# A vision tower on eight cores: the second embedding part on ScalarE's DMA queue, the first norm's result transposed uncentred, the second row maximum subtracted by TensorE

**Trace summary.** The page is one execution under the profiler, slowest core; times in us unless marked ns, Lnnn a source line. Parts: engine busy times, 40 slices in busy tenths (PEclk is TensorE's granted clock), DMA queues, the critical chain, the costliest instruction groups (busy, mean ns, idle before and its releaser), DMA issues.

```text
span 59.0 us, 1232 instructions; the slowest of 8 cores (57.1 to 59.0 us)
## 1 busy us (share of the span) xinstructions
PE 52.4 (89%) x393; PEld 38.1 (65%) x393; DVE 24.8 (42%) x66; ACT 24.6 (42%) x41; POOL 39.5 (67%) x28
## 2 busy tenths in 40 slices
PE   0997996998899999798999999999999999999900
PEld 0315243684599875565866666669697987999800
DVE  1000004377489588863170368875124402350020
ACT  0000193007154979939891572178063560240000
POOL 4940000031999796999999999999999999900000
PEclk9999999999999999999999988888899999999999
DMA  0399999999999997999999999941000000000002
GB/s 0 69 333 125 264 269 324 325 345 331 333 327 303 324 347 258 336 308 289 297 272 356 317 347 336 361 189 44 0 0 0 0 11 0 0 0 0 0 0 51
DMA packets 3921, 11.49 MB, mean 195 GB/s; under 512 B 609, under 2 KB 1154, under 8 KB 3916
## 3 DMA queue, kind: packets, MB, share of 16 engines
q1 hardware_dynamic: 3680, 11.16, 59.9%
q10 hardware_dynamic: 236, 0.26, 2.0%
HBM read 11.35 MB, written 0.08 MB: 194 GB/s over the span
## 4 chain that ended last, share of the span: by engine, by line
PE 64%; DVE 11%; DMA 9%; issue 6%; ACT 1%; POOL 1%; ACTq 1%; DVEq 1%; POOLq 0%
DMA rows<-in_rows 9%; PE ps L624 7%; PE ps L625 7%; PE ps L629 7%; PE ps L455 6%; PE ps L457 6%; PE ps L456 6%; PE ps L642 4%; PE ps L516 3%; PE ps L652 3%; PE ps L526 2%; PE ps L451 2%; PE ps L546 2%; DVE row_max L747 2%; PE ps L586 2%
## 5 line engine op out<-in xcount | busy, mean ns | idle before, releaser
L851 POOL TENSOR_TENSOR wide_lo<-raw,wide_hi 128x1024 fp32r<-128x1024 f32 x15 | 35.2, 2373 | 0.9 <-ACT wide_hi L371 0.9
L371 ACT ACTIVATE wide_hi<-raw 128x1024 fp32r<-128x1024 f32 x15 | 15.6, 1051 | 5.4 <-DMA raw<-in_wide 4.8
L846 POOL TENSOR_TENSOR rstd<-veps,neg_half 74x1 f32<-74x1 f32 x3 | 1.6, 546 | 10.4 <-DVE veps L706 8.6
L451 PE MATMUL ps<-zeros 128*128 128x512 bf16 x20 | 7.2, 477 | 1.6 <-DVE zeros L693 1.6
L455 PE MATMUL ps<-wide_hi,hid_t_hi 128*74 128x256 f32 x28 | 8.1, 290 | 0.0
L456 PE MATMUL ps<-wide_lo,hid_t_hi 128*74 128x256 f32 x28 | 7.9, 283 | 0.0
L457 PE MATMUL ps<-wide_hi,hid_t_lo 128*74 128x256 f32 x28 | 7.9, 283 | 0.0
L624 PE MATMUL ps<-wide_hi,x2t_hi 128*74 128x512 f32 x16 | 6.9, 429 | 0.0
L625 PE MATMUL ps<-wide_lo,x2t_hi 128*74 128x512 f32 x16 | 6.6, 416 | 0.0
L822 DVE TENSOR_TENSOR hid_t_lo<-ps,hid_t_hi 128x296 fp32r<-128x296 f32 x7 | 3.2, 465 | 7.8 <-ACT hid_t_hi L432 7.8
L432 ACT ACTIVATE hid_t_hi<-ps 128x296 fp32r<-128x296 f32 x7 | 2.8, 417 | 8.0 <-PE ps L642 8.0
(11 more groups left out here) (98 smaller groups left out, 72.6 us busy)
## 6 DMA issues: line engine op xcount, KB each, us to landing
raw<-in_wide SPq DMA_DIRECT2D x16, 512.0 KB, 16.8
w_qk<-in_w_qk SPq DMA_DIRECT2D x1, 768.0 KB, 8.7
embed_in<-in_embed SPq DMA_DIRECT2D x2, 336.0 KB, 4.8
w_v<-in_w_v SPq DMA_DIRECT2D x1, 512.0 KB, 12.9
embed_in<-in_embed SPq DMA_DIRECT2D x2, 168.0 KB, 6.4
w_o<-in_w_o SPq DMA_DIRECT2D x1, 256.0 KB, 11.7
gam_bet<-in_gam_bet ACTq DMA_DIRECT2D x1, 128.0 KB, 6.4
const<-in_const SPq DMA_DIRECT2D x1, 69.5 KB, 6.9
```

The costliest lines, as they stand in the source:

```text
L371: act.activation(wide[0][:, i % SPLIT], raw[:, i % RAW], ACT.Copy).then_inc(wide_hi, 1)
L451: pe.matmul(ps[:, bank, :], zeros[:, 0:P], zeros[:], start=True, stop=True)
L851: pool.tensor_tensor(wide[1][:, i % SPLIT], raw[:, i % RAW], f32(wide[0][:, i % SPLIT]), ALU.subtract).then_inc(wide_lo, 1)
```

**Old kernel.**

- time, median of 3 runs: 60.49 us (60.31 to 60.51)
- the profiled execution's own time: 60.55 us
- its span on the slowest core (core 7): 59.0 us
- spans of the eight cores: 57.1 to 59.0 us
- TensorE busy: 52.4 us (89%)
- VectorE, ScalarE, GpSimd busy: 24.8, 24.6, 39.5 us
- of the chain that ended last: TensorE: 64%
- of it: VectorE, DMA, issue: 11%, 9%, 6%

**Task.**

```python
def tok(x):                       # 768 -> 256, then a layer norm with gamma and beta
    h = concatenate([cls, patchify(x) @ W + b]) + pos_embedding
    return (h - mean(h)) * rsqrt(var(h) + 1e-5) * gamma + beta

def attn(x):                      # 16 heads of 16; x is layernorm(h)
    q = x @ Wq
    short = softmax(q @ k_s.T / 4 + decay_bias) @ v_s
    long = softmax(q @ k_l.T / 4) @ v_l
    return (a * short + (1 - a) * long) @ Wo        # a = sigmoid(mix_weight)

def ffn(x):                       # 32 experts of 128; x is layernorm(h)
    gates = sigmoid(x @ expert_sel.T), all but the 4 largest set to 0
    return sum over e of (relu(x @ keys[e]) * gates[:, e]) @ values[e]

h = tok(x);  h = h + attn(layernorm(h));  h = h + ffn(layernorm(h))
```

**Modification.**

- The second embedding part is issued by ScalarE's queue instead of SyncE's, ahead of `rows`, which is now ahead of `bias`. ScalarE runs a tiny Copy before it waits for `rows`. TensorE adds the rows' product after the third embedding part instead of after the second.
- TensorE transposes `h1` instead of the centred `xc`; ScalarE copies the turned `h1` to SBUF. TensorE spreads the mean over the partitions by one more transposition, and VectorE subtracts it from the turned copy. One quarter of the bias products moves behind that transposition, and two pairs of products of zeros there are gone.
- For the second image VectorE no longer subtracts the row maximum; TensorE adds the negated maximum with an identity product, in the middle of the first image's value products.
- The identity product of `h1` into `attended_ps` comes before the second image's probabilities are transposed, where four products of zeros were; those are gone.

```diff
@@ -53,6 +53,7 @@
 EMBED_CUTS = (0, 2, 4, 5, 6)
 ROW_ALIGN = 16
+BESIDE = 1
...
@@ -260,6 +262,7 @@
+        mean_spread_ps = ps[:, 2, 256:256 + T]
...
@@ -329,7 +332,8 @@
         @block.sync
         def _(sp):
             for i, (a, z) in enumerate(EMBED_PARTS):
-                sp.dma_start(embed_in[:, a:z], dram[f"embed{i}"]).then_inc(embed_landed[i], 16)
+                if i != BESIDE:
+                    sp.dma_start(embed_in[:, a:z], dram[f"embed{i}"]).then_inc(embed_landed[i], 16)
             sp.dma_start(const[:], dram["const"]).then_inc(const_landed, 16)
             sp.dma_start(w_qk[:], dram["w_qk"]).then_inc(w_qk_landed, 16)
             for i in range(NW):
@@ -347,11 +351,15 @@
 
         @block.scalar
         def _(act):
+            a, z = EMBED_PARTS[BESIDE]
+            act.dma_start(embed_in[:, a:z], dram[f"embed{BESIDE}"]).then_inc(embed_landed[BESIDE], 16)
+            act.dma_start(rows[:], dram["rows"]).then_inc(rows_landed, 16)
             act.dma_start(bias_in[:], dram["bias"]).then_inc(bias_landed, 16)
-            act.dma_start(rows[:], dram["rows"]).then_inc(rows_landed, 16)
             for i, (a, z) in enumerate(((0, SLOT), (SLOT, T))):
                 act.dma_start(gam_bet[a:z].rearrange("t a d -> t (a d)"),
                               dram["gam_bet"].to_broadcast([z - a, 2 * D])).then_inc(gb_landed[i], 16)
+            act.wait_ge(zeros_done, 1)
+            act.activation(first_table[:], f32(zeros[0:1, 0:4]), ACT.Copy)
             act.wait_ge(rows_landed, 16)
             act.activation(rows_2[0][:], rows[:], ACT.Copy).then_inc(rows_hi, 1)
             act.wait_ge(bias_landed, 16)
@@ -386,7 +394,10 @@
                                scale=mix[0:KEYS, 3:4]).then_inc(v_copied, 1)
 
             def exps(b):
-                act.wait_ge(sub_done, b + 1)
+                if b == 0:
+                    act.wait_ge(sub_done, 1)
+                else:
+                    act.wait_ge(sub_done_pe, 1)
                 act.activation(score_groups(b), score_groups(b), ACT.Exp).then_inc(exp_done, 1)
 
             def copy_turned(u):
@@ -394,6 +405,8 @@
                 to, src = copy_probs(*UNITS[u])
                 act.activation(to, src, ACT.Copy).then_inc(p_copied_act, 1)
 
+            act.wait_ge(h1_turned, 1)
+            act.activation(h1_t[:], turned_ps, ACT.Copy).then_inc(h1_t_kept, 1)
             make_high(0)
             make_high(1)
@@ -459,15 +472,14 @@
             pe.wait_ge(zeros_done, 1)
             keep_clock(6, EMBED_IDLE_BANK)
 
-            def add_bias(b):
-
-                for half in range(DK):
-                    for t, first, row, count in SEGMENTS[half]:
-
-                        n = SLOT if t == SHARED else P
-                        pe.matmul(score_rows(b, t, first, n), pick[:, row % N:row % N + n],
-                                  bias[:].rearrange("p (r n) -> p r n", r=2), start=t == 0,
-                                  stop=False, skip_group_check=True)
+            def add_bias(b, half):
+
+                for t, first, row, count in SEGMENTS[half]:
+
+                    n = SLOT if t == SHARED else P
+                    pe.matmul(score_rows(b, t, first, n), pick[:, row % N:row % N + n],
+                              bias[:].rearrange("p (r n) -> p r n", r=2), start=t == 0,
+                              stop=False, skip_group_check=True)
 
             for i, (a, z) in enumerate(EMBED_PARTS):
                 pe.wait_ge(embed_landed[i], 16)
@@ -477,6 +489,7 @@
                     keep_clock(2, EMBED_IDLE_BANK)
                 if i == 1:
                     keep_clock(2, EMBED_IDLE_BANK)
+                if i == len(EMBED_PARTS) - 2:
                     pe.wait_ge(rows_lo, 1)
                     for part in rows_2:
                         pe.matmul(embed_ps, rows_2[0][:, 0:T], part[:, T:T + D], start=False, stop=False)
@@ -485,20 +498,22 @@
             keep_clock(2, NORM_IDLE_BANK)
             pe.wait_ge(pick_ready, 1)
             pe.wait_ge(bias_ready, 1)
-            add_bias(0)
-            add_bias(1)
-            keep_clock(2, NORM_IDLE_BANK)
+            add_bias(0, 0)
+            add_bias(0, 1)
+            add_bias(1, 0)
 
             pe.wait_ge(const_landed, 16)
-            pe.wait_ge(xc_ready, 1)
+            pe.wait_ge(h1_ready, 1)
             for k in range(DK):
-                mm = pe.transpose(turned_ps[:, k, :], xc[:, k * P:(k + 1) * P], constant("ident")[0:T, 0:T])
-            mm.then_inc(xc_turned, 1)
+                mm = pe.transpose(turned_ps[:, k, :], h1[:, k * P:(k + 1) * P], constant("ident")[0:T, 0:T])
+            mm.then_inc(h1_turned, 1)
+
+            pe.wait_ge(mean_ready, 1)
+            pe.transpose(mean_spread_ps, mv[:, 1, 0:1].to_broadcast([T, P]), constant("ident")[0:T, 0:T]).then_inc(mean_spread, 1)
+            add_bias(1, 1)
 
             pe.wait_ge(rstd_ready, 2)
             pe.transpose(rstd_ps, rstd[:, 1:2].to_broadcast([T, P]), constant("ident")[0:T, 0:T]).then_inc(rstd_spread, 1)
-
-            keep_clock(2, NORM_IDLE_BANK)
 
             pe.wait_ge(xct_ready, 1)
             pe.wait_ge(w_qk_landed, 16)
@@ -522,15 +537,23 @@
                 for half in range(DK):
                     pe.wait_ge(k_copied, half + 1)
                     for t, first, row, count in SEGMENTS[half]:
-                        last = half == DK - 1 and t == NT - 1
+                        last = half == DK - 1 and t == NT - 1 and b == 0
                         mm = pe.matmul(score_rows(b, t, first, count), q_own[:, b, half, row:row + count], kt[:, half, b],
                                        start=False, stop=last, skip_group_check=True)
                 mm.then_inc(s_done, 1)
+
+            def less_max_late():
+
+                pe.wait_ge(max_done, B)
+                pe.matmul(score_groups(B - 1), constant("ident"), of_groups(row_max, B - 1), start=False, stop=True,
+                          skip_group_check=True).then_inc(sub_done_pe, 1)
 
             pe.wait_ge(w_v_landed, 16)
             pe.wait_ge(pads_done, 1)
             for b in range(B):
                 for r in range(2):
+                    if b == 0 and r == 1:
+                        less_max_late()
                     for k in range(DK):
                         n = SLOT if r == 0 else N
                         mm = pe.matmul(v_ps(b)[r * SLOT:r * SLOT + n], xt[:, k, b * N:b * N + n], w_v[:, k, r, :],
@@ -571,10 +594,9 @@
                 pe.matmul(centred_ps[:, k, :], constant("ident"), xct[:, k, :], start=k == 0, stop=False, skip_group_check=True)
             turn_probs(0)
             turn_probs(1)
-            keep_clock(4, NORM_IDLE_BANK)
+            pe.matmul(attended_ps, constant("ident")[0:T, 0:T], h1[:], start=True, stop=False)
             turn_probs(2)
             turn_probs(3)
-            pe.matmul(attended_ps, constant("ident")[0:T, 0:T], h1[:], start=True, stop=False)
             weigh_values(0)
             weigh_values(1)
 
@@ -702,7 +724,12 @@
 
             def moments(which, src):
                 chain(dve.bn_stats(stats[:, which], src))
-                chain(dve.bn_aggr(mv[:, which], stats[:, which]))
+                aggregated = dve.bn_aggr(mv[:, which], stats[:, which])
+                if which == 1:
+                    aggregated.then_inc(mean_ready, 1)
+                    dve.wait_ge(mean_ready, 1)
+                else:
+                    chain(aggregated)
                 dve.tensor_scalar(veps[:, which:which + 1], mv[:, which, 1:2], EPS, None, ALU.add).then_inc(var_ready, 1)
 
 
@@ -715,13 +742,14 @@
             dve.scalar_tensor_tensor(h1[:], hg_ps, rstd[:, 0:1], gam_bet[:, 1, :], ALU.mult, ALU.add).then_inc(h1_ready, 1)
             dve.wait_ge(h1_ready, 1)
             moments(1, h1[:])
-            dve.tensor_scalar(xc[:], h1[:], mv[:, 1, 0:1], None, ALU.subtract).then_inc(xc_ready, 1)
+            dve.wait_ge(h1_t_kept, 1)
+            dve.wait_ge(mean_spread, 1)
+            dve.tensor_tensor(xct[:], h1_t[:], mean_spread_ps.rearrange("p (o t) -> p o t", o=1).to_broadcast([P, DK, T]),
+                              ALU.subtract).then_inc(xct_ready, 1)
 
             dve.wait_ge(mix_exp, 1)
             chain(dve.tensor_scalar(mix[:, 1:2], mix[:, 0:1], 1.0, None, ALU.add))
 
-            dve.wait_ge(xc_turned, 1)
-            dve.tensor_copy(xct[:], turned_ps).then_inc(xct_ready, 1)
             dve.wait_ge(xct_ready, 1)
             dve.wait_ge(rstd_spread, 1)
             dve.wait_ge(pads_done, 1)
@@ -744,11 +772,11 @@
 
             def row_maxima(b):
                 dve.wait_ge(s_done, b + 1)
-                dve.tensor_reduce(row_max[:, b], score_groups(b), AX.X, ALU.max).then_inc(max_done, 1)
+                dve.tensor_reduce(row_max[:, b], score_groups(b), AX.X, ALU.max, negate=True).then_inc(max_done, 1)
 
             def less_max(b):
                 dve.wait_ge(max_done, b + 1)
```

(16 more changed lines are left out.)

**Effect.** Run time went up by 13.6%.

| | before | after |
|---|---|---|
| time, median (lowest to highest) | 60.50 us (60.31 to 60.67) | 68.84 us (68.23 to 69.04) |
| span of the profiled execution, slowest core | 59.0 us (core 7) | 67.5 us (core 3) |
| spans of the eight cores | 57.1 to 59.0 us | 64.9 to 67.5 us |
| mean granted clock of the cores | 0.96 to 1.00 | 0.87 to 0.92 |

The changed kernel is slower: the ratio of after to before is 1.136, with a 95% interval of 1.128 to 1.144.

A forecast was written before the change was run, and what follows sets the result against it. A chain of short steps bounds the kernel up to the experts, then TensorE without a gap. Embedding 1.3 us, second norm 0.4 and softmax 0.1 sum to 1.8 us: 60.49 - 1.8 = 58.7 us, range 57.9 to 59.8 us.

The forecast's parts named there:

- The one way to a slower kernel that the prediction named: Embedding: rows, then bias land at 10 us or more, VectorE stalls before the first moments; 61.0 us, chance of slower 0.05.
- the one that booked the pair on the path as 0.43 us of gain: Second norm: the zeros, 0.43 us, leave the path to the queries, within about 0.4 us net.
- what would stand behind the second part in ScalarE's queue (`rows`): Embedding: rows now stands behind 336 KB in its queue, expected to cost some 0.3 us.
- The step on the table load: Embedding: the tiny Copy puts ScalarE's function table load into the wait for rows, 1.28 us off.
- The prediction's 0.4 us: Second norm: xc, 0.27 us, and zeros, 0.43 us, leave; a quarter of the bias products joins; about 0.4 us net.
- 0.1 us of gain: Softmax: 0.55 us subtraction and 0.86 us of zeros leave; identity product and a wait for the maximum enter; 0.1 us.
- where the prediction estimated 0.6: Softmax: identity product over 370 columns in TensorE's values, an estimated 0.6 us by 0.43 us for one of 256.
- from the experts on TensorE had no gap: Experts to the end: TensorE has no gap, so time won earlier should reach the end.
- GpSimd's low halves were never waited for: Last experts: GpSimd's low halves start little earlier than now, but they have slack.

**Why the prediction was wrong.**

The prediction was 58.7 us, 1.8 us faster. The kernel took 68.84 us, 8.3 us slower, far outside the range of 57.9 to 59.8 us. The direction was wrong. The one way to a slower kernel that the prediction named, `rows` and `bias` landing at 10 us or more, did not come: on the slowest core they had landed by 8.4 and 9.7 us, before they were needed, and the kernel lost time elsewhere.

**The main cause: the products of zeros in the norm held TensorE's clock.** The change took out two pairs of them, 0.86 us of work. The step that failed is the one that booked the pair on the path as 0.43 us of gain: it had no term for what the clock would do without them, and it left the other pair out. Taken out of the kernel before with nothing else changed, the same two pairs raised the time from 60.27 to 66.04 us. In the profiled one of those runs the granted clock fell from 1.00 to 0.50, from 2.4 to 1.2 GHz, on all eight cores, and the mean clock of all 40 cores lay at 0.89 to 0.92, against 0.97 to 1.00 in the kernel before. Put back into the changed kernel they took it from 68.84 to 62.88 us. In the changed kernel's profile the clock fell at 19.5 us and came back at about 33 us, and keys, scores and values ran through all of that: the queries-to-experts stretch took 21.0 us, against 14.6 us in the same kernel with the zeros back.

The Trainium skill, "TensorE: Matmul & The Clock Gate", section "Part 1: The HAM clock gate", says that the two states are half and full clock and that activity releases the throttle; by those two levels, the trace agrees, but here the half clock stayed for 10 to 14 us although TensorE was busy without a gap. Its section "HAM oscillation" lays the falling back to long idle gaps in which TensorE waits for data. Here the longest wait of TensorE on another engine between 14 us and the fall was 0.49 us, for the mean (0.8 us where only the zeros were taken out): the measurement decides. What TensorE did before the fall was a stretch of short transpositions and 74-column products with short gaps.

**The second cause: the second embedding part on a second queue delays the first one.** The prediction asked what would stand behind the second part in ScalarE's queue (`rows`) and gave that 0.3 us. It did not ask what now runs beside the first part. With the embedding part of the change alone the time rose from 60.27 to 62.74 us; with the second part back on SyncE's queue, and the rest of it kept, it was 60.31 us. So the queue costs 2.4 us. With it the first 336 KB landed 4.2 to 6.2 us after issue instead of 3.1 to 3.9 us in the kernel before, and in 3.1 to 4.3 us with the second part back on SyncE's queue. TensorE, which cannot begin without them, first stood idle (2.9 us on the slowest core of the changed kernel) and then ran at 1.2 GHz until about 12 us. The Trainium skill, "DMA: Bandwidth & Descriptors", section "Issuing engines are not separate DMA queues", says that transfers started by different engines run on the same 16 DMA engines and interleave. The trace agrees: with the embedding part of the change alone the first two parts landed within 0.5 us of each other on every core. Both were there at 5.6 to 7.5 us instead of 6.6 to 7.7 us, a little sooner, but the one needed first came later.

**The step on the table load failed too.** The prediction took 1.28 us off because a table load of that length stood on the chain between `rows` and TensorE's row product. With that load moved into the wait, and `rows` first in its queue, the time did not change (60.31 against 60.27 us, ratio 0.998 to 1.007). The row product's own wait in the kernel before was only 0.48 us on core 7, whose chain the prediction read, because other work of TensorE filled the rest:

```profile
9.59 0.31 PE L482 MATMUL ps<-rows_hi 39*74 39x256 f32 x1 [0.48 <-DVE rows_lo L696]
```

Core 3 of the same execution had no such wait, and still took its first moments at 11.80 us, later than core 7 at 11.13 us:

```profile
10.22 0.34 PE L482 MATMUL ps<-rows_hi 39*74 39x256 f32 x1
```

Five of the eight cores had none; for them the landing of the embedding parts and the half clock at the start set the time. Core 7 was the slowest in that execution although it was not the last out of the embedding: its clock stood at 0.81 from 33 to 42 us, and core 3 with its clock at 1.00 took only 0.4 us less. The gain of one core is worth little where another is as late.

**Norm, apart from the zeros.** The prediction's 0.4 us (the subtraction of the mean and a pair of zeros off the path, a quarter of the bias products onto it) was met in size: from the first moments to the queries 4.39 us instead of 4.83. But with the zeros back in the changed kernel that stretch takes 4.83 us again (13.34 to 18.17 us on its slowest core). The saving was the zeros, and the rest of the move gained nothing.

**Softmax.** The prediction counted 0.1 us of gain. With the two pairs of zeros back in the changed kernel and the clock held, the stretch from queries to experts took 14.61 us against 14.05 in the kernel before, a loss of 0.6 us. TensorE's timeline with the zeros back shows where:

```profile
23.42 1.08 PE L562 MATMUL ps<-w_v,xt 128*64 128x256 f32 x4
24.43 0.89 PE L551 MATMUL ps<-row_max,const 128*128 128x370 f32 x2
25.25 1.92 PE L562 MATMUL ps<-w_v,xt 128*37 128x256 f32 x12
```

The identity product holds TensorE for 0.82 us (24.43 to 25.25), where the prediction estimated 0.6. And the values, cut in two by it, take 1.01 + 1.85 = 2.86 us on the chain, against 1.90 us before (21.33 to 23.23 us). The Trainium skill, the page on the clock gate, "Part 3: Packing small matmuls — row/col tiling", says that products with small outputs placed in different column groups run at the same time; the values' 64-row and 37-row products are such neighbours, and the stretch of 1.90 us for products of 0.43 us each, eight of them, agrees. That the cut broke one such pair apart fits the 0.96 us but was not tried by itself. Against these stood the 0.86 us of zeros and the wait of TensorE that left. On ScalarE a rounding of expert weights also came to stand right in front of the attention output's copy (the rounding from 29.47 us, the copy at 30.46 us), and the chain of that execution runs through it. Before, the rounding in front of the copy was over before the copy was due. What this costs was not tried by itself.

**The sum, by runs.** Moving `rows` and the table load 0.04 us (60.31 - 60.27), the second queue 2.43 us (62.74 - 60.31), the norm and softmax moves with the clock held 0.14 us (62.88 - 62.74), the lost zeros 5.96 us (68.84 - 62.88): 8.57 us, which is 68.84 - 60.27. The third figure is smaller than the noise between the runs, and the last is taken across two sets of runs, in which the kernel before took 60.50 and 60.27 us. The direct figure for the zeros is that of the kernel before without them: 5.77 us (66.04 - 60.27).

What held: from the experts on TensorE had no gap and GpSimd's low halves were never waited for, so time lost ahead did go through to the end.

**What to carry to other kernels.**

A stretch of TensorE's filler products is not free time to be collected: before taking it out, look at the granted clock of the stretches behind it, and price the removal by what those would cost at half clock. A step on the chain is worth at most the idle time of the engine that waits at its end, and with eight cores, of the slowest one. Before trusting the chain of the slowest core, look at what made it the slowest. A transfer moved to a second queue runs beside the transfers of the first one, so ask which one is needed first.

**What the runs showed of the hardware.**

- TensorE's granted clock fell from 1.00 to 0.50 after a norm in which it was never idle for long: 1.44 of 2.00 us busy in the changed kernel from 16 to 18 us, not far under the 1.53 of 2.00 us from 14 to 16 us of the kernel before, where it held. Core 7 of the changed kernel was busy for 1.68 and 1.76 of 2.00 us in the two stretches before its fall at about 18.3 us. Busy time alone did not foretell it.
- Once fallen it stayed so for 10 to 14 us although TensorE was busy without a gap, in 128x74 products most of all, and came back in the values or the products right behind them.
- A wait for the first embedding part could also bring the clock down. Where it had already come up, it fell from 1.00 to 0.50 at about 8 us after waits of 2.7 to 3.2 us (core 7 of the changed kernel 2.7 us, core 1 of the one with the first pair back 3.2 us, cores 0 and 2 of the kernel with the embedding part alone 3.0 and 2.9 us), and it held after a wait of 1.4 us (core 7 of the latter).
- Holding was a matter of chance between the extremes: of the cores of one and the same program some fell and some held. With the second pair back 17 of 40 had a mean clock under 0.95, with the first pair back 4 of 48.
- At the start of a run the records show a granted clock of 1.00 while a pair of 512-column products takes 1.06 us, later 0.59 us: there the durations tell the clock, and the clock column does not.
